# The first batch of a linear-attention and expert layer, reordered ahead of and inside the first turn of the loop, with shorter VectorE lists

### Which function is being tuned?

```python
xn = layernorm(x)                                   # x: (8, 512, 256)
q, k, v = split(xn @ W_qkv.T)                       # 16 heads of 16
q_p, k_p = elu(q @ proj) + 1, elu(k @ proj) + 1     # 128 features a head
kv    = einsum('bhnf,bhnd->bhfd', k_p, v)
attn  = einsum('bhnf,bhfd->bhnd', q_p, kv) / (q_p . sum_n k_p + 1e-8)
logits = xn @ Wr + br                               # 8 experts, the best two kept
weights = softmax(where(logits >= second best, logits, -inf))
h = gelu(einsum('td,edh->eth', xn, W1) + b1)        # hidden 1024
out = x + attn @ W_out.T + b_out + sum_e weights_e * (h @ W2 + b2)
```

### Which lines change?

- The k half of batch 0 is copied in two halves of six DMAs, each with its own semaphore; the first eight units of batch 0 run in the order of these halves, and units 0 to 3 (TensorE and ScalarE) stand ahead of the loop's list.
- Batch 0's transposes follow the layer norm token block by token block; the warm-up matmuls go from 28 to 25. Batch 1's normalisation and transposes stand ahead of the loop, the latter in the bank DEN.
- Batch 0's routing moves from ahead of the loop into units 5 to 9 of the first turn, and the low part of W_out from unit 6 to 14.
- The inverse square root has 9 dependent VectorE steps, not 12: a cubic step and a Newton step in place of three Newton steps, and one seed instruction in place of two.
- The mask is written once, in bf16. The running counts of the four token blocks are no longer added on VectorE; TensorE adds them in PSUM with three more small matmuls a batch, and VectorE makes one sum over the blocks.
- TensorE reads the next expert's tile numbers in every tile of a loop, after the fourth group of ffn1, into one of two register sets; before, it read them when an expert began. For 384-row tiles, the last four chunks of ffn2 are taken in one go for each of the first two row blocks.

```diff
-WARM = 28
+WARM = 25
...
+    def k_unit(u, first):
+
+        if first and u < 8:
+            return (u % 4) // 2, 2 * (u % 2) + u // 4
+        return u // 4, u % 4
...
+        def stack_first_k():
+
+            def piece(src, r, part, done):
+                sp.dma_start(Sk[32 * part:32 * part + 32, place_of(r):place_of(r) + 2, :].bitcast(F32),
+                             src[32 * r:32 * r + 32, :, :].bitcast(F32)).then_inc(done, 16)
+
+            sp.wait_ge(qkh_rdy, 2)
+            for r, part in ((0, 0), (1, 2), (0, 2), (1, 0)):
+                piece(kdh, r, part, sk_half)
+            sp.wait_ge(qkl_rdy, 2)
+            for r in range(2):
+                piece(kdl, r, 1, sk_half)
+            for r, part in ((2, 0), (3, 2), (2, 2), (3, 0)):
+                piece(kdh, r, part, sk_ld)
+            for r in range(2, 4):
+                piece(kdl, r, 1, sk_ld)
...
-        stack_k(0)
+        stack_first_k()
...
-            nc.tensor.matmul(POS[:, 0:NT * E], ones[:, :], cumb[:, :, :], start=False, stop=True)
+            for d in range(1, NT):
+                nc.tensor.matmul(POS[:, d * E:NT * E], ones[:, :], mskb[:, 0:NT - d, :], start=False, stop=False,
+                                 skip_group_check=True)
+            nc.tensor.matmul(POS[:, 0:NT * E], ones[:, :], cumb[:, :].unsqueeze(1).to_broadcast([P, NT, E]),
+                             start=False, stop=True)
...
-                if u == 0:
-                    pe.wait_ge(sk_ld, STACK_INC * (b + 1))
-                n, c = u // 4, u % 4
+                if first and u == 0:
+                    pe.wait_ge(sk_half, STACK_HALF)
+                if u == (4 if first else 0):
+                    pe.wait_ge(sk_ld, STACK_INC * (b + 1) - STACK_HALF)
+                n, c = k_unit(u, first)
                 for s in range(2):
                     pr = 2 * c + s
-                    last = nc.tensor.matmul(F[c][:, s * D:(s + 1) * D], Sk[0:SROWS, place_of(pr), n * P:(n + 1) * P],
+                    last = nc.tensor.matmul(F[u % 4][:, s * D:(s + 1) * D], Sk[0:SROWS, place_of(pr), n * P:(n + 1) * P],
...
-                unit(b, u)
+                if not (first and u < 4):
+                    unit(b, u, first)
+                if first and u == 7:
+                    prefix(0)
...
-                if u == 2:
-                    if not first:
-                        pe.wait_ge(att_rdy, 4 * b - 2)
+                if u == 2 and not first:
+                    pe.wait_ge(att_rdy, 4 * b - 2)
                     tokens_T(b + 1, 0)
-                    if first:
-                        pe.wait_ge(v_rdy, NT)
-                    else:
-                        pe.wait_ge(o_rdy, 2 * b)
+                    pe.wait_ge(o_rdy, 2 * b)
...
+        def first_tokens_T():
+
+            for n in range(NT):
+                if n < NT - 1:
+                    pe.wait_ge(xn_first, n + 1)
+                else:
+                    pe.wait_ge(xn_rdy, 1)
+                for k in range(KT):
+                    last = nc.tensor.transpose(F[k][:, n * P:(n + 1) * P], xn[:, n, k * P:(k + 1) * P], ident)
+                    if n == NT - 1:
+                        last.then_inc(xT_full, 1)
...
-        for k in range(KT):
-            tokens_T(0, k, F[k])
+        first_tokens_T()
...
         qk_group(0, 2)
+        pe.wait_ge(s_ones, 32)
+        pe.wait_ge(s_stack, 1)
+        for u in range(2):
+            unit(0, u, first=True)
         qk_rest(0, 2)
         pe.wait_ge(qkl_rdy, 2)
         qk_group(0, 3)
         pe.wait_ge(v_rdy, NT)
-        prefix(0)
+        tokens_T(1, 0, DEN)
+        tokens_T(1, 1)
+        for u in range(2, 4):
+            unit(0, u, first=True)
         qk_rest(0, 3)
         pe.wait_ge(qkl_rdy, 4)
-        pe.wait_ge(s_ones, 32)
-        pe.wait_ge(s_stack, 1)
...
+        def load_numbers(e, w):
+
+            _, (first, full, end) = nc.values_load_multi_w_load_instructions(
+                tile_nums[0:1, bass.ds(e, 1), :], engines=(pe.engine,))
+            for r, v in zip(NUMS[w], (first & 127, full & 127, end & 127)):
+                pe.reg_mov(r, v)
...
+                if m == 3:
+                    load_numbers(e + 1, 1 - w)
+            late = (range(MT - 4, MT),) if n == SUB else (range(MT - 4, MT - 2), range(MT - 2, MT))
+            for chunks in (range(MT - 4), *late):
...
+        load_numbers(0, 0)
         ffn2(0, 0, 1)
+        load_numbers(1, 1)
...
-        def expert(e, w):
-
-            first, full, end = tiles_of(e)
-            with pe.If(first < full):
-                with pe.Fori(first, full) as g:
-                    tile(g, e, w)
-            short_tiles(e, w, full, end)
...
+        def tiles(e, w, skip=0):
+
+            first, full, end = [pe.snap(r) for r in NUMS[w]]
+            with pe.If(first + skip < full):
+                with pe.Fori(first + skip, full) as g:
+                    tile(g, e, w)
...
-                exp(b, u)
+                if not (first and u < 4):
+                    exp(b, u)
+                if first and u == 6:
+                    route(0)
...
+        exp(0, 0)
+        exp(0, 1)
         qk_lo(0, 2)
-        route(0)
         qk_hi(0, 3)
+        tokens_hi(1, 0, DEN)
+        tokens_hi(1, 1)
+        exp(0, 2)
+        exp(0, 3)
...
-            y, z = rs[:, (i // 3 - 1) % 2, :], rs[:, i // 3 % 2, :]
+            seed, cubic, root = rs[:, 1, :], rs[:, 0, :], rs[:, 1, :]
             join()
             if i == 0:
                 link(V.tensor_scalar(var[:, :], mv[:, :, 1], EPS, None, ALU.add))
             elif i == 1:
-                link(V.tensor_scalar(rbits[:, :], var[:, :].bitcast(I32), 1, None, ALU.logical_shift_right))
+                link(V.tensor_scalar(seed.bitcast(I32), var[:, :].bitcast(I32), -0.5, float(0x5F3759DF), ALU.mult, ALU.add))
             elif i == 2:
-                link(V.tensor_scalar(rs[:, 0, :].bitcast(I32), rbits[:, :], -1.0, float(0x5F3759DF), ALU.mult, ALU.add))
-            elif i % 3 == 0:
-                link(V.tensor_tensor(rtmp[:, 0, :], y, y, ALU.mult))
-            elif i % 3 == 1:
-                link(V.scalar_tensor_tensor(rtmp[:, 1, :], rtmp[:, 0, :], -0.5, var[:, :], ALU.mult, ALU.mult))
+                link(V.tensor_tensor(rtmp[:, 0, :], seed, seed, ALU.mult))
+            elif i == 3:
+                link(V.tensor_tensor(rtmp[:, 1, :], rtmp[:, 0, :], var[:, :], ALU.mult))
+            elif i == 4:
+                link(V.scalar_tensor_tensor(rtmp[:, 0, :], rtmp[:, 1, :], -10.0 / 3.0, rtmp[:, 1, :], ALU.add, ALU.mult))
+            elif i == 5:
+                link(V.scalar_tensor_tensor(cubic, rtmp[:, 0, :], 5.0, seed, ALU.add, ALU.mult))
+            elif i == 6:
+                link(V.tensor_tensor(rtmp[:, 0, :], cubic, cubic, ALU.mult))
+            elif i == 7:
+                link(V.scalar_tensor_tensor(rtmp[:, 1, :], rtmp[:, 0, :], -0.5 * CUBE ** 3, var[:, :], ALU.mult, ALU.mult))
             else:
-                link(V.scalar_tensor_tensor(z, rtmp[:, 1, :], 1.5, y, ALU.add, ALU.mult))
-
-        def norm_rows(b, lo, hi):
+                link(V.scalar_tensor_tensor(root, rtmp[:, 1, :], 1.5 * CUBE, cubic, ALU.add, ALU.mult))
+
+        def norm_rows(b, lo, hi, in_blocks=False):
...
+                if in_blocks and n < NT - 1:
+                    last.then_inc(xn_first, 1)
...
-            V.tensor_copy(cum[:, 0, :], cum[:, NT, :])
+            V.tensor_tensor(cumb[:, :], cumb[:, :], msum[:, :], ALU.add)
...
-            link(V.tensor_tensor(msk[:, :, :], lg[:, :, :], top8[:, :, 1:2].to_broadcast([P, NT, E]), ALU.is_ge))
-            join()
-            V.tensor_copy(mskb[:, :, :], msk[:, :, :])
             V.tensor_tensor(tie[:, :], top8[:, :, 2], top8[:, :, 1], ALU.is_ge)
+            V.tensor_tensor(mskb[:, :, :], lg[:, :, :], top8[:, :, 1:2].to_broadcast([P, NT, E]), ALU.is_ge).then_inc(mask_rdy, 1)
 
         def route_count(b):
 
-            for n in range(NT):
-                link(V.tensor_tensor(cum[:, n + 1, :], cum[:, n, :], msk[:, n, :], ALU.add))
-                join()
-            V.tensor_copy(cumb[:, :, :], cum[:, 0:NT, :]).then_inc(mask_rdy, 1)
+            dve.wait_ge(mask_rdy, b + 1)
+            link(V.tensor_reduce(msum[:, :], mskb[:, :, :].rearrange("p n e -> p e n"), AX_X, ALU.add))
...
-                if u == 0:
+                if u == 0 and not first:
                     norm_rows(b + 1, 0, 4)
+                if first and u == 5:
+                    route_top(0)
+                    route_mask(0)
+                if first and u == 6:
+                    route_count(0)
+                if first and u == 7:
+                    route_weights(0)
+                if first and u == 8:
+                    numbers_of(0)
+                if first and u == 9:
+                    dve.wait_ge(s_zero, 2)
+                    slots_of(0)
                 if u == 2:
-                    tokens_lo(b + 1, 0)
...
-                if u == 6 and first:
+                if u == 14 and first:
```

(120 more changed lines are left out.)

### What does the profiler show before the change?

How to read it: one execution, slowest core, us unless ns; L and a number is a source line. 1 busy time by engine, 2 the same in 40 slices (tenths; PEclk the granted TensorE clock), 3 DMA queues, 4 the chain that set the end, 5 groups by cost and what they waited for, 6 DMA issues and landing times.

```text
span 701.5 us, 17274 instructions
## 1 busy us (share of the span) xinstructions
PE 684.2 (98%) x5482; PEld 602.3 (86%) x5483; DVE 511.6 (73%) x1308; ACT 476.1 (68%) x875; POOL 227.1 (32%) x169
## 2 busy tenths in 40 slices
PE   8899999999999998999999999999999999999996
PEld 5676777777777776589999999999999999999996
DVE  8899989898989878848567675555767554477544
ACT  5687979796979696776567774447775444577552
POOL 1323232323232324643242432225223222322422
PEclk9999999999999999999999999999999999999999
DMA  8866474747474648865455663336646333454532
GB/s 261 203 180 170 108 227 106 226 107 226 107 227 106 197 106 226 228 180 167 78 100 137 118 167 46 46 55 102 178 66 166 50 53 52 81 125 109 69 47 22
DMA packets 87204, 91.63 MB, mean 131 GB/s; under 512 B 60049, under 2 KB 73361, under 8 KB 84897
## 3 DMA queue, kind: packets, MB, share of 16 engines
q1 hardware_dynamic: 71426, 59.36, 34.2%
q0 software_dynamic: 13872, 18.75, 15.3%
q10 hardware_dynamic: 1872, 13.11, 5.1%
HBM read 39.32 MB, written 26.67 MB: 94 GB/s over the span
## 4 chain that ended last, share of the span: by engine, by line
PE 80%; DVE 6%; issue 4%; SPq 3%; DMA 3%; ACT 2%; POOL 1%; POOLq 0%; DVEq 0%
PE F L502 9%; PE F L503 9%; PE F L504 9%; PE WK L502 5%; PE WK L504 4%; PE WK L503 4%; PE NUM L502 4%; PE NUM L504 4%; PE NUM L503 4%; PE DEN L574 4%; PE DEN L503 3%; PE DEN L502 3%; PE DEN L504 3%; PE F L565 3%; PE F L559 3%
## 5 line engine op out<-in xcount | busy, mean ns | idle before, releaser
L1864 POOL DMA_INDIRECT out<-ysb,icur x75 | 119.6, 1594 | 273.9 <-DVE ysb L1695 245.7
L1161 ACT ACTIVATE h<-F,b1c 128x384 f32<-128x384 f32 x200 | 112.2, 575 | 141.4 <-PE F L504 133.1
L1672 DVE TENSOR_TENSOR hl<-h,hh 128x768 fp32r<-128x768 f32 x100 | 96.3, 964 | 113.8 <-ACT hh L1165 113.8
L1015 ACT ACTIVATE e_ring<-F 128x512 f32<-128x512 f32 x256 | 145.3, 620 | 35.6 <-PE F L559 32.7
L502 PE MATMUL F<-gxh,wh 128*128 128x384 f32 (+1 forms) x400 | 129.1, 323 | 1.5 <-issue 1.1
L504 PE MATMUL F<-gxh,wl 128*128 128x384 f32 (+1 forms) x400 | 128.0, 320 | 0.0
L503 PE MATMUL F<-gxl,wh 128*128 128x384 f32 (+1 forms) x400 | 128.0, 320 | 0.0
L1798 POOL DMA_INDIRECT xg<-rows,slots x64 | 64.0, 1000 | 174.5 <-PE F L559 142.5
L1405 DVE SCALAR_TENSOR_TENSOR kp<-F,e_ring 128x512 f32<-128x512 f32 x128 | 82.6, 681 | 12.4 <-PE DEN L574 5.9
L1405 DVE SCALAR_TENSOR_TENSOR qp<-F,e_ring 128x512 f32<-128x512 f32 x128 | 84.9, 684 | 5.7 <-ACT e_ring L1015 4.6
L1165 ACT ACTIVATE hh<-h 128x768 fp32r<-128x768 f32 x100 | 84.7, 847 | 3.3
(11 more groups left out here) (252 smaller groups left out, 1558.3 us busy)
## 6 DMA issues: line engine op xcount, KB each, us to landing
wraw<-experts ACTq DMA_DIRECT2D x12, 1024.0 KB, 6.4
gblk<-xg SPq DMA_DIRECT2D x100, 96.0 KB
Sk<-kdh SPq DMA_DIRECT2D x64, 128.0 KB, 2.4
Sq<-qdh SPq DMA_DIRECT2D x64, 128.0 KB
xin<-x SPq DMA_DIRECT2D x8, 512.0 KB, 6.6
Sk<-kdl SPq DMA_DIRECT2D x32, 128.0 KB, 2.4
Sq<-qdl SPq DMA_DIRECT2D x32, 128.0 KB
xres<-x SPq DMA_DIRECT2D x8, 512.0 KB
```

The costliest lines, as they stand in the source:

```text
L1015: A(e_ring[:, u % 4, :], F[u % 4][:, :], ACT.Exp, bias=EXP_BIAS, scale=1.0 / DOWN).then_inc(exp_done, 1)
L1161: A(h32[:, m, :], F[m % 4][:, 0:T], ACT.Gelu, bias=b1c[:, w, m:m + 1]).then_inc(gelu, 1)
L1672: V.tensor_tensor(hl[:, 2 * q:2 * q + 2, :], h32[:, 2 * q:2 * q + 2, :], f32(hh[:, 2 * q:2 * q + 2, :]), ALU.subtract).then_inc(hl_rdy, 1)
L1864: pool.indirect_dma_start(out, bass.IndirectOffsetOnAxis(icur[:, s, :], 0), ysb[:, s, :], None, bounds_check=last_token, compute_op=ALU.ad ...
```

### How fast was the old version?

| | |
|---|---|
| time, median of 3 runs | 704.22 us (703.76 to 704.52) |
| profiled execution | 703.8 us, span 701.5 us |
| PE busy | 684.2 us (98%) |
| DVE busy | 511.6 us (73%) |
| ACT busy | 476.1 us (68%) |
| POOL busy | 227.1 us (32%) |
| share of the last chain: PE, DVE, issue, SPq, DMA | 80%, 6%, 4%, 3%, 3% |

### What did the forecast say?

It took SyncE's queue, then a busy VectorE, to pace the first turn, with PE busy 77.34 of 78 us later. 1.5 + 0.6 + 0.9 = 3.0 us off 704.2 gave 701.2 us, 8 in 10 between 698.6 and 703.9.

### Did it help?

The kernel now needs 0.54% less time.

The changed kernel took 699.79 us (median of 4 executions, 699.57 to 700.86) against 703.99 us before: ratio 0.9946, 95% interval 0.9931 to 0.996, so 4.2 us less. Measured again beside two of the experiments it took 700.74 us against 703.68: ratio 0.9959, interval 0.9947 to 0.9971, 2.9 us less. The profiled execution took 700.86 us, its span is 698.7 us (701.5 before).

A forecast was written before the change was run, and what follows sets the result against it.

The forecast's parts named there:

- The experts, forecast 0.9 us: Where an expert begins, PE loses 1.1 us to issue in four waits; reading numbers early gives back 0.9 us.
- 1.1 us in four waits: In the experts, PE's loss to issue where an expert begins, in waits of up to 0.3 us.
- The first turn, forecast 1.5 us: First turn: 0.3 us, plus 1.2 us from VectorE's shorter list behind unit 16, in sum 1.5 us.
- x for batch 2 would land at most 0.5 us earlier: First turn: SyncE's queue sets the pace, so VectorE reaches unit 16 sooner but mostly waits there for x.
- its shorter list behind it would give 1.2 us: Behind unit 16: fewer count additions, mask and bf16 copies and norm steps on VectorE, estimated at 1.2 us.
- VectorE's 15.15 of 16 us: VectorE's busy time from 40 to 56 us; what leaves its list was said to shorten the turn.
- The later turns, forecast 0.6 us: Six later turns: lighter lists shorten the few waits for VectorE, 0.1 us each, 0.6 us in all.
- The way to a slower end: Register reads in every expert tile stop PE 0.25 us in some 25 tiles, 6 us, ending at 707; slower 0.10.

### Why the prediction held, and where its terms were off

It forecast 701.2 us; the kernel took 699.79, and 700.74 when measured again. The main cause of the measured outcome is in two halves, each measured alone: the expert part alone (above all, tile numbers read ahead) took 2.04 us off, everything else without it 2.07, in sum 4.11 for 4.2 measured (2.9 when measured again). By the traces the first is TensorE no longer stopping where an expert begins, 2.44 us before what the first tile pays for it. The second is a lead that is won up to the first turn's copy of the k-v product and only kept afterwards: 1.1 us where both kernels' traces have a stretch from 27 to 30 us at a granted clock of 0.50, 1.7 to 2.1 us where neither has. The terms came out differently from the forecast's 1.5, 0.6 and 0.9 us, and that the total lay near is in part luck: the experts gave more than twice their term, the later turns nothing, and the first turn's gain arose elsewhere than was said.

- **The experts, forecast 0.9 us, measured 2.04.** The mechanism was right: reading tile numbers when an expert begins stops TensorE, and reading them ahead removes that. The size was read from the idle column, 1.1 us in four waits. That column begins at the modelled end of the matmul before. By starts, one such place costs 0.49 us where the column has 0.24; VectorE's row targets come 0.50 to 0.58 us closer at each of the four, 2.1 us in sum; and the stretch from the second tile to the last row targets went from 367.09 to 364.65 us, 2.44 us; it did so in every trace that has the early reads (364.65 to 364.71) and in none without (367.02 to 367.14). From it goes what the two reads in the first tile cost, 0.8 us between starts for one of them and some 0.9 us for both (8.5 us without them and 9.4 to 9.65 with them from the turning of the second tile's rows to its first matmul). That leaves 1.5 us, within the interval of the 2.04 (1.3 to 3.0). With the reads alone, without the merged chunks of ffn2, the stretch took 364.65 us too, though the kernel took 702.62 us, only 1.06 less, as the second tile began 1.3 us later there than in the kernel before.
- **The first turn, forecast 1.5 us; front and lists together measured 2.07.** The sum was near by luck, as its place was wrong. The step that failed is that x for batch 2 would land at most 0.5 us earlier, that VectorE would wait there, and that its shorter list behind it would give 1.2 us. The load is issued 0.88 us earlier, nothing waits for it, VectorE is at the statistics 1.36 us earlier, and the part behind them, up to the next turn's first transposes, got no shorter (17.90 to 18.14 us in three traces with the old lists, 18.22 to 18.25 in five with the shorter ones). The nine norm steps let VectorE write the first normalised rows 0.56 us earlier (8.50 to 7.94), and the first k copy comes 0.41 us earlier. With the lighter lists alone, which have 25 warm-up matmuls too, the transposes began 0.57 us earlier (10.03 to 9.46). In the changed kernel the norm isn't what they waited for last: they go block by block and begin when the 25 warm-up matmuls are through, at 9.30 us in its first trace and at 8.67 in the second, with the norm at 7.94 in both. So there the cut from 28 warm-up matmuls to 25 must be part of the lead; it wasn't measured apart from the norm steps. That shift, the early units and batch 1's transposes act ahead of unit 16. With the lighter lists alone the kernel took 702.93 us, 1.07 less. VectorE's 15.15 of 16 us was read as a limit; made lighter by 0.6 us it waited 0.9 us for exponentials, while PE still had 15.35 us (15.55 before) and ScalarE the same 14.50. Which of these two bounds that part wasn't tested.
- **The later turns, forecast 0.6 us, measured none.** From the copy in the first turn to that in the seventh it is 207.46 us before and 207.51 after. PE is busy 77.75 of 78 us there, which fits a full TensorE but doesn't prove it.
- **The way to a slower end,** that reads in every tile stop PE by 0.25 us each, did not come: a 384-row tile inside an expert takes 16.95 us with and without the read. It did come, larger, where the same read stands between two row blocks of ffn2 in the first tile.

Open: the two measurements of the same change differ by 1.3 us (4.2 and 2.9); 0.95 us of it is the changed kernel's median, 0.31 that of the kernel before. The changed kernel's executions fall in two groups by mean clock, 699.42 to 700.13 us and 700.86 to 701.73; the faster one held three of four the first time and three of six the second, so the median moves with the mix. The two traces, one of each group, show three places for the difference: 0.53 us up to the first k copy, where the warm-up matmuls took longer, 0.7 us with the stretch at half clock, and 0.4 us between the seventh turn and the second expert tile. In that last piece the traces of all kernels differ in when the second tile's rows are turned, 63.6 to 65.3 us after the copy of the seventh turn. Why the row load lands later in some executions wasn't settled.

### What carries over to other kernels?

Size a stall of TensorE from the starts of the matmuls on either side and from their usual distance, not from the idle column, whose ends are modelled. An engine that is busy 95% of a stretch isn't its limit until a shorter list has been tried: see first which waits end last there. A lead won at the front is kept only if nothing later, such as a load that lands at its own time, hands it back.

### What did the runs show of the hardware that was not expected?

The granted clock fell to 0.50, the lower of its two levels (1.2 of 2.4 GHz), from 27 to 30 us in some executions of one kernel and not in others, with TensorE's longest wait in the microseconds ahead of it at 0.69 us before the change and 1.54 us after; traces with the same two fronts and without the fall have the same waits (0.69 and 1.54 us). In the kernel before the stretch cost little (copy of the first turn at 43.46 us with it, 43.03 and 43.14 without, in two kernels with the same front), in the changed one some 0.7 us; there the six executions with a mean clock of 0.998 or more took 699.42 to 700.13 us, the other four 700.86 to 701.73. With the wait in front of the loop filled by six matmuls none of five executions had a mean clock below 0.998, but its median was 701.13 us. The warm-up matmuls at the start of the kernel stood 0.43 us apart until 5.21 us in one execution of the changed kernel and until 6.49 us in another, then 0.21 us, while the granted clock read 1.00 from the start in both; 25 of them took 7.43 and 8.07 us. And one and the same register read cost 0.8 us in one place of TensorE's list and nothing that the tile's 16.95 us shows in another.
